# A linear-attention and mixture-of-experts layer on eight cores: a second load queue, products and spreads in another order, and broadcasts issued two at a time

## The chip, the cores and the metric

One Trainium2 chip, all 8 cores. Each core has its own engines: PE (TensorE), DVE (VectorE), ACT (ScalarE), POOL (GpSimd) and SP (SyncE), which here only issues transfers. Core c owns 512 tokens, half of a batch row of 1024; the other half is "other" in what follows. The cores exchange nothing. The metric is the device time of the slowest core in microseconds.

## The reference, cut to what matters

x is (4, 1024, 128) in float32. All is computed in float32 or in pairs of rounded parts that give about its precision.

```python
# attention on layernorm(x), 16 heads of 8
qf = elu(q) + 1; kf = elu(k) + 1
denom = sum(qf * sum(kf, over tokens), over head dim) + 1e-6
x = x + ((qf @ (kf^T v)) / denom) @ wo.T + bo
# 8 experts of 256, the two best of each token, on layernorm(x)
logits = x @ router_w.T; probs = softmax(top_k(logits, 2))
y_e = gelu(x @ w1_e.T + b1_e) @ w2_e.T + b2_e
x = x + sum over e of y_e * combine[:, e]
```

## The kernel before

The kernel is one program with an order written out by hand for each engine, and a semaphore for each hand-over.

**Loads.** SP issues all eight loads in a row (L203 to L210): x of the own tokens, x of the other tokens, wk, w_attn (q, v, o), smalls (router, biases, wo), x transposed, w1, w2 (1 MB each).

**Attention.** PE first runs 10 spare products (`keep_busy`, 20 passes), then transposes x of the other tokens (L641), makes wkc (the centred wk, L647), k of the other tokens (k_other, L654), transposes the scaled xs of the own tokens (L660), makes wqv (L664, L665) and the router product (L667), k of the own tokens (k_own, L672), q (L675), and sums kf^T xs over all tokens (L683). DVE takes statistics (L420 to L428), POOL computes rstd and shift from them (L263 to L268); ACT and DVE scale two tiles of xs each (L330, L434). woc, the output weight times [center | router], is L700. Then come ksum (L702), kvT (L703), the denominators (L710), the output weights (L723, L724, copied to w_both by ACT, L361), and for each half of the tokens the reciprocals: DVE (L480), ACT repeats them over columns (L356), PE transposes them (`spread_reciprocals`, L717), DVE scales qs (L487). `residual(j)` (L679) starts the sum of tile j in PSUM, `attention(h)` (L730) ends it for two tiles. x1T (L747) is the same sum transposed.

**Second layernorm and routing.** DVE takes statistics of tiles 0 and 2 (L492), ACT squares tiles 1 and 3 (L368) and takes both square roots (L375); xn2 is made by DVE and ACT (L504, L380). DVE finds the two best experts (L556 to L577), ACT takes a tanh of half the gap (L405), DVE makes `combine` (L582), PE transposes it (L775), DVE halves it into combineT (L586).

**Broadcasts.** SP stores combineT to DRAM (L214), waits for it, and issues eight broadcasts (L218): row e, 2 KB, to all 128 partitions, 256 KB each, one semaphore per expert.

**Experts.** w1, w2 and the activations are split into an upper part (rounded to f32r) and a lower part. For a chunk of 128 hidden units PE makes three products into a PSUM bank (L759, L760, L763), ACT the Gelu twice (upper L400, whole L401), DVE the lower part (`lo`, L536), which also frees the bank. `output_products(n)` (L794, L795, L798) makes y of an expert two experts behind; `weigh(n)` on DVE (L593) waits for broadcast n and scales it; POOL adds six of them (L311), DVE the last (L620, L601). SP stores the output in two halves (L223). The first product of hidden(6,1) waits for `lo` of (4,0), by `wait_h_bank`. The last expert's y is in two halves, weighings 7 and 8. POOL makes the parts of w1 (L283, L285) and of w2 (L291, L293), ACT the upper parts 0 and 1 of w2 (L319).

```python
for e in range(E):
    rows = combine_dram[e * OWN:(e + 1) * OWN, :].rearrange("(o j) p -> o (j p)", o=1)
    sp.dma_start(combine_all[:, e, :], rows.broadcast_to([P, HW])).then_inc(comb_in[e], 16)
```

## Time and profile before

| | |
|---|---|
| median of three runs | 51.34 us (51.20 to 51.42) |
| the profiled execution | 51.79 us |
| its span, slowest core (7) | 50.0 us; the cores: 48.5 to 50.0 |
| PE busy | 43.1 us (86%) |
| DVE busy | 32.6 us (65%) |
| ACT busy | 32.7 us (65%) |
| POOL busy | 30.4 us (61%) |
| DMA | 5.66 MB, in two blocks: 2.5 to 13 us and 29 to 40 us |

Times in rows count from the start of the core's span. The execution's own time is longer than the span, since it also holds what lies before the first and behind the last instruction. PE's end of an instruction is modelled and overlaps the next, so the starts tell more than the durations. A broad look: PE is busy nearly throughout; the loads fill the first quarter; the broadcasts run under the experts' products. Other engines stand idle for parts of the time and their idle time alone says nothing.

### The profile page before, as it was taken

To read this page: it belongs to the slowest core of one execution; us is meant where nothing else is said; L and a number is where in the kernel's file an instruction comes from. 1 tells how busy PE (TensorE), PEld (TensorE's weight loads), DVE (VectorE), ACT (ScalarE), POOL (GpSimd) and SP (SyncE) were. 2 spreads that over 40 slices of the span, in tenths; PEclk is the share of its full clock that TensorE was granted. 3 is DMA by queue.
4 is the path that set the end of the run, shared out by engine and by line. 5 is a ranking of instruction groups with operands and counts; after the bars stand their busy time and mean duration, and the time that the engine had idled before them with its cause. 6 is when DMAs were issued, how large, how long until landed. Compare 5 with 4: busy or idle time off the path is not lost.

```text
span 50.0 us, 824 instructions; the slowest of 8 cores (48.5 to 50.0 us)
## 1 busy us (share of the span) xinstructions
PE 43.1 (86%) x243; PEld 36.5 (73%) x243; DVE 32.6 (65%) x98; ACT 32.7 (65%) x66; POOL 30.4 (61%) x57
## 2 busy tenths in 40 slices
PE   2999999999999979779999999999986999997000
PEld 2999999987889967179948778788745788786000
DVE  0006974693845258779977555659079999999820
ACT  3600148559586497695799999999999959700000
POOL 5890388999999999991039980004609965964000
PEclk9999999999999999999999999999999999999975
DMA  0099799999300000000000015599999400000032
GB/s 0 20 310 284 176 262 339 354 321 354 164 0 13 7 0 0 0 0 0 0 7 9 4 33 89 75 203 175 266 290 382 184 2 0 0 0 0 0 116 94
DMA packets 2645, 5.66 MB, mean 113 GB/s; under 512 B 304, under 2 KB 976, under 8 KB 2384
## 3 DMA queue, kind: packets, MB, share of 16 engines
q1 hardware_dynamic: 2640, 5.61, 38.4%
q8 instruction: 2, 0.03, 0.3%
q14 instruction: 3, 0.02, 0.1%
HBM read 5.33 MB, written 0.28 MB: 112 GB/s over the span
## 4 chain that ended last, share of the span: by engine, by line
PE 40%; DMA 19%; DVE 18%; issue 8%; ACT 8%; SPq 1%; DVEq 0%; ACTq 0%
DMA combine_all<-combine_dram 16%; PE bank L632 12%; DVE hidden_lo L536 8%; DVE weighted_y L593 7%; PE bank L683 4%; DMA combine_dram<-combineT 3%; PE bank L710 2%; PE bank L672 2%; PE bank L759 2%; PE bank L654 2%; PE bank L675 2%; PE bank L641 2%; PE bank L679 2%; DVE acc L620 1%; ACT hidden_hi L400 1%
## 5 line engine op out<-in xcount | busy, mean ns | idle before, releaser
L400 ACT ACTIVATE hidden_hi<-bank,smalls_sb 128x512 fp32r<-128x512 f32 x16 | 12.3, 769 | 1.4 <-PE bank L763 1.4
L311 POOL TENSOR_TENSOR acc<-acc,weighted_y 128x512 f32<-128x512 f32 x6 | 7.7, 1291 | 8.0 <-DVE weighted_y L593 7.9
L536 DVE TENSOR_TENSOR hidden_lo<-bank,hidden_hi 128x512 fp32r<-128x512 f32 x16 | 10.7, 684 | 2.4 <-ACT bank L401 2.3
L401 ACT ACTIVATE bank<-bank,smalls_sb 128x512 f32<-128x512 f32 x16 | 11.9, 746 | 0.0
L759 PE MATMUL bank<-xn_hi,w_hi 128*128 128x512 f32 (+1 forms) x20 | 7.4, 371 | 1.2 <-DVE hidden_lo L536 0.6
L593 DVE SCALAR_TENSOR_TENSOR weighted_y<-bank,smalls_sb,combine_all 128x512 f32<-128x512 f32 (+1 forms) x9 | 6.1, 686 | 2.1 <-DMA combine_all<-combine_dram 2.1
L632 PE MATMUL bank<-one 128*128 128x128 f32 x30 | 6.4, 394 | 1.0 <-DVE one L415 1.0
L760 PE MATMUL bank<-xn_hi,w_lo 128*128 128x512 f32 (+1 forms) x20 | 7.0, 349 | 0.0
L763 PE MATMUL bank<-xn_lo,w_hi 128*128 128x512 f32 (+1 forms) x20 | 6.8, 348 | 0.0
L632 PEld LDWEIGHTS bank<-one 128*128 128x128 f32 x30 | 6.1, 303 | 1.0 <-DVE one L415 1.0
L794 PE MATMUL bank<-hidden_hi,w_hi 128*128 128x512 f32 (+1 forms) x18 | 6.6, 371 | 0.0
L795 PE MATMUL bank<-hidden_hi,w_lo 128*128 128x512 f32 (+1 forms) x18 | 6.6, 370 | 0.0
L759 PEld LDWEIGHTS bank<-xn_hi,w_hi 128*128 128x128 f32 x20 | 3.8, 188 | 2.3 <-DVE hidden_lo L536 1.1
L285 POOL TENSOR_TENSOR w_lo<-w_sb,w_hi 128x512 fp32r<-128x512 f32 x4 | 5.1, 1269 | 0.3
L798 PE MATMUL bank<-hidden_lo,w_hi 128*128 128x512 f32 (+1 forms) x18 | 5.2, 370 | 0.0
L293 POOL TENSOR_TENSOR w_lo<-w_sb,w_hi 128x512 fp32r<-128x512 f32 x4 | 5.1, 1286 | 0.2
L763 PEld LDWEIGHTS bank<-xn_lo,w_hi 128*128 128x128 f32 x20 | 3.7, 188 | 0.6
L760 PEld LDWEIGHTS bank<-xn_hi,w_lo 128*128 128x128 f32 x20 | 3.8, 189 | 0.4
L794 PEld LDWEIGHTS bank<-hidden_hi,w_hi 128*128 128x128 f32 x18 | 3.4, 188 | 0.7
L420 DVE BATCH_NORM_STATS2 parts<-x_sb 128x6 f32<-128x128 f32 x8 | 1.7, 280 | 3.3 <-DMA x_sb<-x_tok 3.3
L795 PEld LDWEIGHTS bank<-hidden_hi,w_lo 128*128 128x128 f32 x18 | 3.4, 188 | 0.7
L798 PEld LDWEIGHTS bank<-hidden_lo,w_hi 128*128 128x128 f32 x18 | 3.3, 189 | 0.7
(132 smaller groups left out, 76.8 us busy)
## 6 DMA issues: line engine op xcount, KB each, us to landing
combine_all<-combine_dram SPq DMA_DIRECT2D x8, 256.0 KB, 8.6
w_sb<-w1T SPq DMA_DIRECT2D x1, 1024.0 KB, 7.9
w_sb<-w2T SPq DMA_DIRECT2D x1, 1024.0 KB, 10.1
x_sb<-x_tok SPq DMA_DIRECT2D x2, 256.0 KB, 3.5
xT_sb<-xT SPq DMA_DIRECT2D x1, 256.0 KB, 5.5
out<-acc SPq DMA_DIRECT2D x2, 128.0 KB, 1.7
w_attn_sb<-w_attn SPq DMA_DIRECT2D x1, 192.0 KB, 4.0
smalls_sb<-smalls SPq DMA_DIRECT2D x1, 80.0 KB, 4.4
```

Source lines behind the costliest of these rows:

```text
L311: g.tensor_tensor(acc[:, :], acc[:, :], weighted_y[:, e, :], ALU.add).then_inc(s["added"], 1)
L400: A.activation(hidden_hi[:, i % SPLITS, c, :], h[:, :], ACT.Gelu, bias=smalls_sb[:, k:k + 1]).then_inc(s["hi_done"], 1)
L401: A.activation(h[:, :], h[:, :], ACT.Gelu, bias=smalls_sb[:, k:k + 1]).then_inc(s["gelu_done"], 1)
L536: V.tensor_tensor(hidden_lo[:, i % SPLITS, c, :], h_ps[n][:, :], hidden_hi[:, i % SPLITS, c, :].bitcast(F32), ALU.subtract)\
L593: V.scalar_tensor_tensor(weighted_y[:, e, t], y_ps[n][:, t], smalls_sb[:, B2 + e:B2 + e + 1], combine_all[:, e, t], ALU.add, ALU.mult).the ...
L632: T.matmul(spare[:, 0:P], one[:, :].broadcast_to([P, P]), one[:, :].broadcast_to([P, P]), start=True, stop=True)
L759: T.matmul(dst, w1_hi[:, chunk(i, c)], xn2_hi[:, t], start=True, stop=False)
L760: T.matmul(dst, w1_lo[:, chunk(i, c)], xn2_hi[:, t], start=False, stop=False)
L763: return T.matmul(h_ps[nth(i, c)][:, t], w1_hi[:, chunk(i, c)], xn2_lo[:, t], start=False, stop=True)
L794: T.matmul(dst, w2_hi[:, chunk(i, c)], hidden_hi[:, i % SPLITS, c, t], start=(c == 0), stop=False)
L795: T.matmul(dst, w2_lo[:, chunk(i, c)], hidden_hi[:, i % SPLITS, c, t], start=False, stop=False)
L798: last = T.matmul(dst, w2_hi[:, chunk(i, c)], hidden_lo[:, i % SPLITS, c, t], start=False, stop=(c == FC - 1))
```

## The change

- ACT issues the loads of x of the other tokens and of w_attn at its start; SP issues the other six.
- SP waits for broadcast e-2 before it issues broadcast e.
- PE makes wkc ahead of the transpositions of x, wqv and the router product ahead of k_other, woc ahead of the transpositions of xs, and runs one spare product less. ACT copies wkc first; DVE copies wqv and the router columns ahead of its xs, and woc ahead of kf_own.
- Output weights come straight behind the denominators, then the spread of the first reciprocals, residual 0, the spread of the second, residual 1, attention of the first half, residuals 2 and 3, attention of the second half. ACT repeats both reciprocals ahead of w_both.
- POOL makes all four upper parts of w2; part 0 comes ahead of part 3 of w1, parts 1 to 3 after `combine`.
- The tanh comes between the upper and the whole Gelu of chunk (0, 0). DVE makes `combine` ahead of the second start of the sum, and the first `lo` behind combineT.

```diff
--- before.py
+++ after.py
@@ -39,6 +39,7 @@
     SPLITS = 5
     AHEAD = 2
     COMBINE_AT = 2
+    COMBINE_LOADS = 2
     W_PARTS = 4
     WARM = 10
 
@@ -201,9 +202,7 @@
         def _(sp):
             half = OWN * D
             sp.dma_start(x_sb[:, 0:OWN, :].rearrange("p j d -> p (j d)"), x_tok[:, 0:half]).then_inc(s["x_own_in"], 16)
-            sp.dma_start(x_sb[:, OWN:TILES, :].rearrange("p j d -> p (j d)"), x_tok[:, half:2 * half]).then_inc(s["x_other_in"], 16)
             sp.dma_start(wk_sb[:, :], wkT).then_inc(s["wk_in"], 16)
-            sp.dma_start(w_attn_sb[:, :], w_attn).then_inc(s["w_attn_in"], 16)
             sp.dma_start(smalls_sb[:, :], smalls).then_inc(s["small_in"], 16)
             sp.dma_start(xT_sb[:, :], xT[:, 0:HW]).then_inc(s["xT_own_in"], 16)
             sp.dma_start(w1_sb[:, :], w1T).then_inc(s["w1_in"], 16)
@@ -214,6 +213,8 @@
             sp.dma_start(combine_dram, combineT[:, :]).then_inc(s["comb_stored"], 16)
             sp.wait_ge(s["comb_stored"], 16)
             for e in range(E):
+                if e >= COMBINE_LOADS:
+                    sp.wait_ge(comb_in[e - COMBINE_LOADS], 16)
                 rows = combine_dram[e * OWN:(e + 1) * OWN, :].rearrange("(o j) p -> o (j p)", o=1)
                 sp.dma_start(combine_all[:, e, :], rows.broadcast_to([P, HW])).then_inc(comb_in[e], 16)
 
@@ -285,22 +286,23 @@
                 g.tensor_tensor(w1_lo[:, part(n)], w1_sb[:, part(n)], w1_hi[:, part(n)].bitcast(F32), ALU.subtract)\
                     .then_inc(s["w1_lo_done"], 1)
 
-            def w2_lower(n, own_upper):
-                if own_upper:
-                    pool.wait_ge(s["w2_in"], 16)
-                    g.tensor_copy(w2_hi[:, part(n)], w2_sb[:, part(n)]).then_inc(w2_hi_done[n], 1)
+            def w2_parts(n):
+                pool.wait_ge(s["w2_in"], 16)
+                g.tensor_copy(w2_hi[:, part(n)], w2_sb[:, part(n)]).then_inc(w2_hi_done[n], 1)
                 pool.wait_ge(w2_hi_done[n], 1)
                 g.tensor_tensor(w2_lo[:, part(n)], w2_sb[:, part(n)], w2_hi[:, part(n)].bitcast(F32), ALU.subtract)\
                     .then_inc(s["w2_lo_done"], 1)
 
-            for n in range(W_PARTS):
-                w1_parts(n)
-            w2_lower(0, False)
-            w2_lower(1, False)
+            w1_parts(0)
+            w1_parts(1)
+            w1_parts(2)
+            w2_parts(0)
+            w1_parts(3)
 
             pool.wait_ge(s["combine_done"], 1)
-            w2_lower(2, True)
-            w2_lower(3, True)
+            w2_parts(1)
+            w2_parts(2)
+            w2_parts(3)
 
             for e in range(POOL_ADDS):
                 pool.wait_ge(s["weighed"], e + 1)
@@ -314,16 +316,16 @@
         def _(act):
             A = nc.scalar
 
-            def w2_upper(n):
-                act.wait_ge(s["w2_in"], 16)
-                A.activation(w2_hi[:, part(n)], w2_sb[:, part(n)], ACT.Copy).then_inc(w2_hi_done[n], 1)
+            half = OWN * D
+            act.dma_start(x_sb[:, OWN:TILES, :].rearrange("p j d -> p (j d)"), x_tok[:, half:2 * half]).then_inc(s["x_other_in"], 16)
+            act.dma_start(w_attn_sb[:, :], w_attn).then_inc(s["w_attn_in"], 16)
+
+            act.wait_ge(s["wkc_ps_done"], 1)
+            A.activation(wkc[:, :], wkc_ps, ACT.Copy).then_inc(s["wkc_done"], 1)
 
             for h in range(2):
                 act.wait_ge(s["xT_other_ps_done"], h + 1)
                 A.activation(xT_other[:, cols(2 * h, 2)], xT_other_ps[h][:, PAIR], ACT.Copy).then_inc(s["xT_other_done"], 1)
-
-            act.wait_ge(s["wkc_ps_done"], 1)
-            A.activation(wkc[:, :], wkc_ps, ACT.Copy).then_inc(s["wkc_done"], 1)
 
             act.wait_ge(s["shift_done"], 1)
             for j in pairs[0]:
@@ -357,11 +359,9 @@
                              rden[:, heads].unsqueeze(2).broadcast_to([P, OWN // 2 * NH, DH]), ACT.Copy).then_inc(s["rden_rows_done"], 1)
 
             reciprocal_columns(0)
+            reciprocal_columns(1)
             act.wait_ge(s["w_ps_done"], 2)
             A.activation(w_both[:, :], w_ps, ACT.Copy).then_inc(s["w_done"], 1)
-            reciprocal_columns(1)
-            w2_upper(0)
-            w2_upper(1)
 
             def square(j):
                 act.wait_ge(s["x1_ps_done"], j + 1)
@@ -398,13 +398,12 @@
                 if i >= SPLITS:
                     act.wait_ge(s["y_done"], i - SPLITS + 1)
                 A.activation(hidden_hi[:, i % SPLITS, c, :], h[:, :], ACT.Gelu, bias=smalls_sb[:, k:k + 1]).then_inc(s["hi_done"], 1)
+                if i == 0 and c == 0:
+                    act.wait_ge(s["gaps_done"], 1)
+                    A.activation(tanh_gaps[:, :, :], gaps[:, :, :], ACT.Tanh, scale=0.5).then_inc(s["tanh_done"], 1)
                 A.activation(h[:, :], h[:, :], ACT.Gelu, bias=smalls_sb[:, k:k + 1]).then_inc(s["gelu_done"], 1)
 
-            gelu_hi_then_whole(0, 0)
-            act.wait_ge(s["gaps_done"], 1)
-            A.activation(tanh_gaps[:, :, :], gaps[:, :, :], ACT.Tanh, scale=0.5).then_inc(s["tanh_done"], 1)
-            gelu_hi_then_whole(0, 1)
-            for i in range(1, E):
+            for i in range(E):
                 for c in range(FC):
                     gelu_hi_then_whole(i, c)
 
@@ -429,6 +428,10 @@
 
 
 
+            dve.wait_ge(s["wqv_ps_done"], 1)
+            V.tensor_copy(wqv[:, :], wqv_ps).then_inc(s["wqv_done"], 1)
+            dve.wait_ge(s["router_ps_done"], 1)
+            V.tensor_copy(center[:, D:D + E], router_ps).then_inc(s["router_done"], 1)
             dve.wait_ge(s["shift_done"], 1)
             for j in pairs[1]:
                 last = V.tensor_scalar(xs[:, j, :], x_sb[:, j, :], rstd1[:, j:j + 1], shift[:, j:j + 1], ALU.mult, ALU.add)
@@ -439,8 +442,6 @@
                 dve.wait_ge(s["k_other_ps_done"], h + 1)
                 V.tensor_tensor(k_other[:, t, :], k_other_ps[h][:, PAIR].rearrange("p (j d) -> p j d", d=D),
                                 rstd1[:, OWN + 2 * h:OWN + 2 * h + 2].unsqueeze(2).broadcast_to([P, 2, D]), ALU.mult).then_inc(s["k_other_done"], 1)
-            dve.wait_ge(s["wqv_ps_done"], 1)
-            V.tensor_copy(wqv[:, :], wqv_ps).then_inc(s["wqv_done"], 1)
             for h in range(2):
                 t = slice(2 * h, 2 * h + 2)
                 dve.wait_ge(s["k_other_done"], h + 1)
@@ -455,22 +456,21 @@
 
             for h in range(2):
                 key_features(exp_other_ps[h][:, PAIR], 1, h, "exp_k_other", "k_other_pos", h + 1, "kf_other_done")
+            dve.wait_ge(s["woc_ps_done"], 1)
+            V.tensor_copy(woc[:, :], woc_ps).then_inc(s["woc_done"], 1)
             for h in range(2):
                 key_features(exp_own_ps[:, cols(2 * h, 2)], 0, h, "exp_k_own", "k_own_pos", 1, "kf_own_done")
-            dve.wait_ge(s["router_ps_done"], 1)
-            V.tensor_copy(center[:, D:D + E], router_ps).then_inc(s["router_done"], 1)
             dve.wait_ge(s["exp_q_done"], 1)
             dve.wait_ge(s["q_pos_done"], 1)
             V.scalar_tensor_tensor(qfT[:, :], exp_q_ps[:, :], 1.0, q_pos[:, :], ALU.min, ALU.add).then_inc(s["qf_done"], 1)
 
-            dve.wait_ge(s["woc_ps_done"], 1)
-            V.tensor_copy(woc[:, :], woc_ps).then_inc(s["woc_done"], 1)
             dve.wait_ge(s["ksum_done"], 1)
             dve.wait_ge(s["masks"], 2)
             V.tensor_tensor(ksum_heads[:, :], ksum_ps, head_of[:, :], ALU.mult).then_inc(s["ksum_heads_done"], 1)
 
             dve.wait_ge(s["kvT_ps_done"], 1)
             V.tensor_tensor(kvT_heads[:, :], kvT_ps, head_mask[:, :], ALU.mult).then_inc(s["kvT_done"], 1)
+
 
             def heads(h):
                 return slice(h * OWN // 2 * NH, (h + 1) * OWN // 2 * NH)
@@ -576,12 +576,11 @@
             after(keys)
             selected = step(V.tensor_tensor(chosen[:, :, :], order[:, :, :], over_experts(key8[:, :, 1:2]), ALU.is_ge))
 
-            start_of_sum(1)
             after(selected)
             dve.wait_ge(s["tanh_done"], 1)
             V.scalar_tensor_tensor(combine[:, :, :].rearrange("p e j -> p j e"), tanh_gaps[:, :, :], 1.0, chosen[:, :, :],
                                    ALU.add, ALU.mult).then_inc(s["combine_done"], 1)
-            lo(0, 0)
+            start_of_sum(1)
             dve.wait_ge(s["combT_ps_done"], 1)
             V.tensor_scalar(combineT[:, :], combT_ps, 0.5, None, ALU.mult).then_inc(s["combT_done"], 1)
 
@@ -600,6 +599,7 @@
                 dve.wait_ge(s["added"], E - 1)
                 V.tensor_tensor(acc[:, t], acc[:, t], weighted_y[:, E - 1, t], ALU.add).then_inc(s["summed"], 1)
 
+            lo(0, 0)
             lo(0, 1)
             lo(1, 0)
             lo(1, 1)
@@ -634,6 +634,11 @@
             pe.wait_ge(s["one_set"], 1)
             keep_busy(WARM, bank[7])
 
+            pe.wait_ge(s["wk_in"], 16)
+            pe.wait_ge(s["consts"], 3)
+            T.matmul(wkc_ps, center[:, 0:D], wk_sb[:, 0:D], start=True, stop=True).then_inc(s["wkc_ps_done"], 1)
+            keep_busy(2, bank[7])
+
             pe.wait_ge(s["consts"], 4)
             pe.wait_ge(s["x_other_in"], 16)
             for h in range(2):
@@ -642,10 +647,11 @@
                 last.then_inc(s["xT_other_ps_done"], 1)
             keep_busy(2, bank[7])
 
-            pe.wait_ge(s["wk_in"], 16)
-            pe.wait_ge(s["consts"], 3)
-            T.matmul(wkc_ps, center[:, 0:D], wk_sb[:, 0:D], start=True, stop=True).then_inc(s["wkc_ps_done"], 1)
-            keep_busy(3, bank[7])
+            pe.wait_ge(s["w_attn_in"], 16)
+            T.matmul(wqv_ps[:, cols(0)], center[:, 0:D], w_attn_sb[:, 0:D], start=True, stop=True)
+            T.matmul(wqv_ps[:, cols(1)], center[:, 0:D], w_attn_sb[:, D:2 * D], start=True, stop=True).then_inc(s["wqv_ps_done"], 1)
+            pe.wait_ge(s["small_in"], 16)
+            T.matmul(router_ps, center[:, 0:D], smalls_sb[:, ROUTER:ROUTER + E], start=True, stop=True).then_inc(s["router_ps_done"], 1)
 
             pe.wait_ge(s["wkc_done"], 1)
             for h in range(2):
@@ -653,18 +659,14 @@
                 for j in pairs[h]:
                     last = T.matmul(k_other_ps[h][:, cols(j % 2)], xT_other[:, cols(j)], wkc[:, :], start=True, stop=True)
                 last.then_inc(s["k_other_ps_done"], 1)
+            pe.wait_ge(s["router_done"], 1)
+            T.matmul(woc_ps, wo_sb, center[:, :], start=True, stop=True).then_inc(s["woc_ps_done"], 1)
 
             for h, scaled in enumerate(("xs_act", "xs_dve")):
                 pe.wait_ge(s[scaled], 1)
                 for j in pairs[h]:
                     last = T.transpose(xsT_ps[h][:, cols(j % 2)], xs[:, j, :], ident[:, :])
                 last.then_inc(s["xsT_ps_done"], 1)
-
-            pe.wait_ge(s["w_attn_in"], 16)
-            T.matmul(wqv_ps[:, cols(0)], center[:, 0:D], w_attn_sb[:, 0:D], start=True, stop=True)
-            T.matmul(wqv_ps[:, cols(1)], center[:, 0:D], w_attn_sb[:, D:2 * D], start=True, stop=True).then_inc(s["wqv_ps_done"], 1)
-            pe.wait_ge(s["small_in"], 16)
-            T.matmul(router_ps, center[:, 0:D], smalls_sb[:, ROUTER:ROUTER + E], start=True, stop=True).then_inc(s["router_ps_done"], 1)
 
             for h in range(2):
                 pe.wait_ge(s["xsT_done"], h + 1)
@@ -696,8 +698,6 @@
                 T.matmul(den_ps[d], ones[:, :], eps_spread[:, :], start=True, stop=False)
 
 
-            pe.wait_ge(s["router_done"], 1)
-            T.matmul(woc_ps, wo_sb, center[:, :], start=True, stop=True).then_inc(s["woc_ps_done"], 1)
             pe.wait_ge(s["knT_done"], 1)
             T.matmul(ksum_ps, knT[:, :], ones[:, 0:NH], start=True, stop=True).then_inc(s["ksum_done"], 1)
             T.matmul(kvT_ps, wqv[:, cols(1)], knT[:, :], start=True, stop=True).then_inc(s["kvT_ps_done"], 1)
@@ -731,17 +731,17 @@
 
             denominators(0)
             denominators(1)
+            pe.wait_ge(s["kvT_done"], 1)
+            output_weights()
+            spread_reciprocals(0)
             pe.wait_ge(s["x_boT_done"], 1)
             residual(0)
+            spread_reciprocals(1)
             residual(1)
-            pe.wait_ge(s["kvT_done"], 1)
-            output_weights()
-            residual(2)
-            spread_reciprocals(0)
-            spread_reciprocals(1)
-            residual(3)
             pe.wait_ge(s["w_done"], 1)
             attention(0)
+            residual(2)
+            residual(3)
             attention(1)
 
             T.matmul(x1T_ps[:, :], w_both[:, 0:D], qsT[:, :], start=True, stop=True).then_inc(s["x1T_ps_done"], 1)
```

## Rows read from the trace of the kernel before

**Rows 1.** Spans and mean granted clock of the cores.

```profile
core 2: 49.4 us, clock 0.981
...
core 7: 50.0 us, clock 0.980
```

**Rows 2.** Timeline of SP, core 7: start us, us, engine, line, operation, tiles, count.

```profile
1.23 0.42 SPq L204 DMA_DIRECT2D x_sb<-x_tok  x1
...
28.00 4.56 SPq L218 DMA_DIRECT2D combine_all<-combine_dram  x8
```

**Rows 3.** The chain that ended last: start us, us, what.

```profile
14.25 0.31 PE bank L700 x2
...
28.38 8.16 DMA combine_all<-combine_dram
```

**Rows 4.** Timeline of DVE, core 7; in brackets idle time before and its releaser.

```profile
25.55 0.22 DVE L582 SCALAR_TENSOR_TENSOR combine<-tanh_gaps,chosen 128x32 f32<-128x32 f32 x1 [0.32 <-ACT tanh_gaps L405]
...
26.26 0.27 DVE L586 TENSOR_SCALAR combineT<-bank 32x128 f32<-32x128 f32 x1
...
36.56 0.75 DVE L593 SCALAR_TENSOR_TENSOR weighted_y<-bank,smalls_sb,combine_all 128x512 f32<-128x512 f32 x1 [1.57 <-DMA combine_all<-combine_dram]
...
44.66 1.19 DVE L593 SCALAR_TENSOR_TENSOR weighted_y<-bank,smalls_sb,combine_all 128x512 f32<-128x512 f32 x2
...
47.40 0.42 DVE L601 TENSOR_TENSOR acc<-acc,weighted_y 128x256 f32<-128x256 f32 x1
```

**Rows 5.** Timeline of PE, core 7.

```profile
5.40 1.06 PE L641 MATMUL bank<-ident,x_sb 128*128 128x128 f32 x4
...
9.88 1.14 PE L672 MATMUL bank<-wkc,xsT 128*128 128x128 f32 x8
...
16.01 0.71 PE L679 MATMUL bank<-center,x_boT 128*128 128x136 f32 x4
...
18.47 1.18 PE L730 MATMUL bank<-w_both,qsT 128*128 128x136 f32 x8
...
25.32 0.40 PE L763 MATMUL bank<-xn_lo,w_hi 128*128 128x512 f32 x1
25.82 0.29 PE L775 MATMUL bank<-ident,combine 128*32 128x128 f32 x1
...
37.97 0.50 PE L759 MATMUL bank<-xn_hi,w_hi 128*128 128x512 f32 x1 [0.64 <-DVE hidden_lo L536]
```

**Rows 6.** Timeline of DVE, core 3.

```profile
25.81 0.27 DVE L586 TENSOR_SCALAR combineT<-bank 32x128 f32<-32x128 f32 x1
...
46.05 0.42 DVE L601 TENSOR_TENSOR acc<-acc,weighted_y 128x256 f32<-128x256 f32 x1
```

**Rows 7.** Timeline of ACT, core 7.

```profile
9.27 0.66 ACT L335 ACTIVATE xsT<-bank 128x256 f32<-128x256 f32 x2 [0.74 <-PE bank L660]
...
16.14 0.42 ACT L356 ACTIVATE rden_rows<-rden 128x256 f32<-128x256 f32 x1 [0.43 <-DVE rden L480]
...
17.50 0.41 ACT L356 ACTIVATE rden_rows<-rden 128x256 f32<-128x256 f32 x1
...
19.79 0.26 ACT L368 ACTIVATE squares<-bank 128x128 f32<-128x128 f32 x1
...
25.22 0.23 ACT L405 ACTIVATE tanh_gaps<-gaps 128x32 f32<-128x32 f32 x1
```

**Rows 8.** DMA issues on the page: KB each, median us from issue to landing.

```profile
x_sb<-x_tok SPq DMA_DIRECT2D x2, 256.0 KB, 3.5
...
smalls_sb<-smalls SPq DMA_DIRECT2D x1, 80.0 KB, 4.4
```

**Rows 9.** The tile wk_sb, core 1: issue to landing of the load of wk.

```profile
DMA to landing us min/median/max: 4.6/4.6/4.6
```

**Rows 10.** The tile combine_all, core 1: issue to landing of the eight broadcasts.

```profile
DMA to landing us min/median/max: 3.7/7.4/8.0
```

**Rows 11.** The tile combine_all, core 7: the same.

```profile
DMA to landing us min/median/max: 5.6/8.6/9.0
```

## The prediction

> **What bounds the kernel now.** I read the spans of the cores first, then the chain that ended last, then the timelines of the engines around each edit.
>
> The slowest core takes 50.0 us, core 2 takes 49.4 [rows 1]. The executed program took 51.79 us, so 1.8 us lie outside the span. On the slowest core the chain runs through PE until the routing, then the store of the combine weights and the eight broadcasts: SP issues the first at 28.00 [rows 2], and the chain stays in these transfers for 8.16 us [rows 3]. What they hold up is small. VectorE sat idle 1.57 us for broadcast 1, weighed y1 at 36.56, and only then [rows 4] split hidden(4,0); the PSUM bank that this split frees is wanted by the first product of hidden(6,1), so PE idled 0.64 us and started it at 37.97 [rows 5]. What the stall costs I take from another core: core 3, whose broadcasts came in time, needed 46.05 - 25.81 = 20.24 us from combineT to its last addition [rows 6]; core 7 needed 47.40 - 26.26 = 21.14 [rows 4]. The stall is worth **0.90 us**, on this core. After it PE paces experts at 12 products each, ACT and DVE have room.
>
> **Early part: two load queues, products moved.** From 5.40 to k_own at 9.88 PE ran without a gap [rows 5]. Its passes there, counted in the code (an f32 product is two, a transposition one): 4 transpositions, 4 spare, 2 wkc, 6 spare, 8 k_other, 4 xsT, 4 wqv, 2 router: 34. Of after: 2 wkc, 4 spare, 4 transpositions, 4 spare, 4 wqv, 2 router, 8 k_other, 2 woc, 4 xsT: 34 again. So nothing is won ahead of k_own. What is lost: wqv and router no longer stand between the xsT transpositions and k_own, and there they hid ACT's copy of xsT. That copy ran from 9.27, 0.66 us for both halves [rows 7]. The transpositions now stand at passes 31 to 34 instead of 25 to 28, six passes of 0.11 less the copy's own lag: the first half is copied at about 10.2, and k_own starts there, 0.3 us later. woc leaves its place at 14.25, where its two passes held up ksum for 0.31 us [rows 3], while VectorE's copy of it held back the masking of ksum. That pays the 0.3 back. On VectorE the copies of wqv and router now stand ahead of xs(2,3), k_other and all behind these; k_other moves by about 0.6, but its exponent on ACT must only be done by exp(k_own) at 11.3, which I put at 11.15: covered, with 0.15 to spare; if the cover goes, each tenth counts in full.
>
> The loads: each half of x took 3.5 us from issue to landing [rows 8]; x_other was issued at 1.23 [rows 2], 0.44 behind x_own. It now leaves beside x_own; as the bytes of both travel together, x_own can land later, by 0 to 0.44 us if both then land when x_other did, and 0.6 if more comes between. PE doesn't need x_other before its 20 warming passes end at 5.40 [rows 5], so an earlier x_other gains nothing. wk is now wanted at 5.40, ahead of the transpositions: issued at 1.23 it lands by 5.8 at the latest (4.6 us on core 1 [rows 9]), which would cost that core 0.4 us. Smalls (4.4 us [rows 8]), issued at the third place of SP's queue, 1.70, land at about 6.1 and are wanted at 8.1: covered. Bounds for the part: -0.1 to +0.6; I take **+0.1**, near the covered end, since both late links (x_own's statistics and k_other) run into work that has some slack.
> The Trainium skill, "DMA: Bandwidth & Descriptors", section "Issuing engines are not separate DMA queues", says that transfers started on several engines run on the same 16 DMA engines and interleave, so that only issue time is saved. By that rule x_own pays for x_other's earlier start, which is rival C below; by the issue times alone the part would be +0.0.
>
> **Middle part: reciprocals behind the output weights.** Denominators end where the first residual began, 16.01 [rows 5]. Output weights now come at once: four passes of 0.11 to 0.12, done at 16.62. The first reciprocal rows are copied by ACT at 16.14 to 16.56, so they are spread at 16.6 and not behind residuals 0 to 2; the second rows, at 17.50 behind w_both before, follow at 16.6 to 17.0 [rows 7]. VectorE scales qs(0) at 17.1 to 17.5 and qs(1) at 17.5 to 17.95. Attention(0) starts at 17.6, residuals 2 and 3 fill 18.05 to 18.5, attention(1) starts at 18.5 and its last tile is done at 19.14. Before, all eight passes began at 18.47 [rows 5] and ended at 18.47 + 8 x 0.115 + 0.25 = 19.64. ACT's second square moves from 19.79 [rows 7] to 19.18; VectorE's statistics of tile 2 limit the other branch: from about 18.95, as against 19.45, so its rstd and xn2 come 0.5 us earlier. Both branches are waited for: the gain is the smaller, about **0.54** with the wait of PE behind x1T's two passes (end at 19.84, xn2 transposed at 20.05 instead of 20.6). Bounds 0.3 to 0.6. The removed ACT casts of w2 lay beside attention; POOL has their work now, four pairs of 1.9 us less what it did before, and w2 parts 1 to 3 end about 31, when y2 first wants part 1 (done at 27): no cost. w1 part 3, now behind w2 part 0, is ready at 22 and wanted after 36.
>
> **Routing.** Tanh ran at 25.22 behind a whole Gelu of 0.57 [rows 7]; VectorE waited 0.32 us for it and made combine at 25.55 [rows 4]. Ahead of that Gelu it runs at 24.65, combine is ready at 25.14, and PE's transposition needs no wait: it comes at 25.55, where product 25.32 ends, instead of 25.82 [rows 5]. That is **0.27 us** for PE and for combineT. lo(0,0) goes behind combineT and ends at about 26.75, PE wants it at 27.3: hidden. The added tanh delays the Gelu of (0,0) by 0.15, with the same cover.
>
> **Broadcasts, two at a time.** SP now waits for broadcast e-2 before issuing e; behind that wait stand the later broadcasts and the output store, which is far. With the shifts above the first leaves at 28.00 - 0.54 + 0.1 - 0.27 = 27.3. Call L the time from an issue to its landing; broadcasts 6 and 7 land at 27.45 + 4L and 0.65 later. They are wanted at the last pair of weighings, 44.66 before [rows 4], less 0.54 - 0.1 + 0.27 + 0.90 = 43.05. So L may be up to 3.90 us. Broadcast 1 must land by about 35.5 less 0.7: L up to 7.0. The trace has L with all eight outstanding: the first took 3.7 us on core 1, 5.6 on core 7 [rows 10, 11], broadcast 1 on core 7 some 8.2 (28.4 to 36.5 [rows 2, 4]); and 3.5 for a 256 KB load among others [rows 8]. Bounds 3.0 to 5.6, the first in its queue at its worst (8.2 stood among seven others); I take 3.5, since the load is the nearest case with little ahead of it in its queue, and from 30 us on the eight issues themselves compete with the first transfers, which the waits end. Then nothing waits: **0.90** is won on core 7.
>
> **Sum** on core 7: -0.54 - 0.27 - 0.90 + 0.1 = -1.61, to 48.4. Core 2 (49.4 [rows 1]), which I count without the stall, goes to 49.4 - 0.71 = 48.7 and becomes the slowest. 50.0 - 48.7 = 1.3 us are won by the slowest core. The profiled execution, 51.79, stands 0.45 above the median of 51.34; I take the same microseconds off both: 50.5 and **50.0**.
>
> **Rivals.**
> A, the forecast: 50.0, between 49.5 and 50.5, chance 0.45.
> B, holding the others back does nothing for the first pair, which stands first in its queue anyway: broadcast 1 takes its 8.2 us, over the 7.0. For it: that, and the first landing of 3.7 us on one core and 5.6 on another with the same queue [rows 10, 11], so something outside the queue delays it. Against it: nothing but the later ones and their issues separates this case from a load's 3.5 us [rows 8]. Then 0.90 stays on core 7: 50.0 - 0.71 = 49.3, median 50.6. Chance 0.17.
> C, loads by two queues cost: x_own 0.6 later, statistics, rstd, xs and k_other late with it, the cover of 0.15 gone: +0.5 on every core: 50.5 and up. Chance 0.17.
> D, the chain of waits becomes the bound, the case on the slow side: L above 3.9 makes VectorE wait for broadcasts 6 and 7 at the end, 4 us per us of L. From L = (44.66 - 27.45)/4 = 4.30 the kernel is slower than before; at 4.6 the last pair lands at 45.85, 1.2 us later than it was weighed: 52.5. For it: 5.6 on core 7. Against it: that value was taken with eight outstanding on each core. Chance 0.12.
> E, several of these at once, or the middle gain swallowed by a later wait: no change, 51.3, chance 0.09.
>
> **Range and chances.** Half a per cent, 0.26 us, is what a measurement tells from no change. A, B and C lie below 51.1. Faster 0.79, same 0.10, slower 0.11 (most of D). The range takes in A to C, the lower end of the middle bound, and combinations of B and C (51.2): 49.4 to 51.2, leaving out D and part of E.
>
> **What would show it.** Right: square(3) about 0.6 earlier, combine no longer waits on tanh behind a Gelu, no idle of PE at hidden(6,1), weighings waiting on no broadcast, broadcasts landing within 3.9 us. Wrong: DVE idle for combine_all at weighings 2, 4 or 6 (D) or at 1 (B); PE idle for wk or x statistics that start after 4.6 (C); PE idle ahead of k_own of over 0.5.

## Result and the profile after

The changed kernel takes 54.2 us (median of 4 runs, 53.46 to 55.46) where the kernel before takes 51.34 (51.2 to 51.42). A program on all eight cores has a second, slower state, in which cores of a die are granted less clock: the ratio of 1.0433 (95% interval 1.0383 to 1.0484) compares the executions outside it, 53.46 and 53.64 us of this kernel, and on the chips of most experiments below nearly all executions are in it, those of the kernel before too (53.1 to 53.5 us). The forecast was 50.0, so not only the size but the sign was wrong. The profiled execution took 53.46 us, its span on the slowest core 51.6; that is 1.67 above the profiled execution of before (51.79), and the working below is made against these two. The median rose by 2.86: other executions than the profiled one lost more, and in them too single cores stand out (52.9 us beside 48.3, 50.2 and 48.8 on the same die), as core 7 does below. I read the spans of the cores first, against [rows 1]:

```profile
core 0: 49.4 us, clock 0.997
core 1: 50.1 us, clock 1.000
core 2: 50.0 us, clock 0.998
core 3: 49.1 us, clock 0.982
core 4: 51.3 us, clock 1.000
core 5: 48.8 us, clock 0.994
core 6: 47.9 us, clock 1.000
core 7: 51.6 us, clock 0.967
```

Before, the cores lay within 1.5 us of each other. Now they lie 3.7 apart, and core 6 ends 1.1 us earlier than it did. Something helps every core and something else hurts some of them by a varying amount. The waits of core 7 (engine, tile and line, what was waited for: us in total, times, longest) and the start of its chain say where:

```profile
DVE parts L419 <- DMA x_sb<-x_tok: 5.8, 1, 5.8
PE bank L639 <- DMA wk_sb<-wkT: 2.2, 1, 2.2
```

```profile
1.23 5.97 DMA wk_sb<-wkT
...
26.84 0.69 ACT hidden_hi L400
27.64 0.55 ACT bank L404
28.19 0.61 ACT hidden_hi L400
```

The chain, whose largest DMA share used to be the combine broadcasts, now starts with the load of wk, and from 26.84 to about 43.8 it runs through ScalarE's Gelus. The timeline of PE on core 7 up to the own keys, with core 1 and core 4 behind it:

```profile
0.97 4.08 PE L632 MATMUL bank<-one 128*128 128x128 f32 x20 [0.97 <-DVE one L414]
7.24 0.49 PE L639 MATMUL bank<-wk_sb,center 128*128 128x128 f32 x2 [2.18 <-DMA wk_sb<-wkT]
7.57 0.90 PE L632 MATMUL bank<-one 128*128 128x128 f32 x4
8.26 1.06 PE L646 MATMUL bank<-ident,x_sb 128*128 128x128 f32 x4
...
13.19 1.16 PE L674 MATMUL bank<-wkc,xsT 128*128 128x128 f32 x8 [0.25 <-ACT xsT L337]
```

```profile
0.97 4.63 PE L632 MATMUL bank<-one 128*128 128x128 f32 x20 [0.97 <-DVE one L414]
7.27 0.49 PE L639 MATMUL bank<-wk_sb,center 128*128 128x128 f32 x2 [1.66 <-DMA wk_sb<-wkT]
...
8.04 0.60 PE L646 MATMUL bank<-ident,x_sb 128*128 128x128 f32 x4
...
11.58 1.16 PE L674 MATMUL bank<-wkc,xsT 128*128 128x128 f32 x8 [0.26 <-ACT xsT L337]
```

```profile
0.98 4.63 PE L632 MATMUL bank<-one 128*128 128x128 f32 x20 [0.98 <-DVE one L414]
6.70 0.80 PE L639 MATMUL bank<-wk_sb,center 128*128 128x128 f32 x2 [1.09 <-DMA wk_sb<-wkT]
7.29 1.06 PE L632 MATMUL bank<-one 128*128 128x128 f32 x4
...
12.86 1.16 PE L674 MATMUL bank<-wkc,xsT 128*128 128x128 f32 x8 [0.25 <-ACT xsT L337]
```

Cores 7 and 1 get wk at the same time, 7.20 and 7.23, yet the own keys start at 13.19 on one and at 11.58 on the other. Read four passes of one kind (L646): 1.06 us on core 7, 0.60 on core 1. The stretches of core 7 (window, wall time, PE busy and count, granted clock, DMA share, GB/s) name the difference:

```profile
7.00:8.00 1.00, 0.76 (x5) 0.87 0.96 275
8.00:9.00 1.00, 1.00 (x7) 0.50 1.07 365
...
10.00:11.00 1.00, 1.00 (x7) 0.50 1.01 320
11.00:12.00 1.00, 1.00 (x11) 0.92 1.05 352
```

The granted clock fell to 0.50, which is the 1.2 GHz level, after PE had waited 2.18 us for wk, and came back to 2.4 GHz only near 11. Seven passes a microsecond instead of eleven. On core 4 the column reads 1.00 throughout, but four passes take 1.06 us there too: its warming passes had run at the slow rate to their end at 5.61 (20 in 4.63 us, 0.23 each), and so did all that followed the wait of 1.09 us, until about 10.5. Core 1 warmed as slowly and came back from 1.66 us of waiting at the full rate. Counted from the landing of wk, the own keys start 4.35 us later on cores 0 to 3 and 5, 5.99 on core 7 and 6.20 on core 4. Against the full rate the clock costs **1.64 us**.
The Trainium skill, "TensorE: Matmul & The Clock Gate", section "HAM oscillation — how this bites in real kernels", describes a kernel whose PE waits for a transfer in every round of its loop and starts each next round at the lower clock. The trace of core 7 agrees in kind (2.18 us of waiting, then 1.64 us lost), though the waits that the page describes are longer, about 3 to 5 us.

Now the late stages of core 7, timeline of DVE, against [rows 4], and of ACT, against [rows 7]:

```profile
27.74 0.22 DVE L581 SCALAR_TENSOR_TENSOR combine<-tanh_gaps,chosen 128x32 f32<-128x32 f32 x1
28.63 0.28 DVE L585 TENSOR_SCALAR combineT<-bank 32x128 f32<-32x128 f32 x1 [0.36 <-PE bank L775]
...
37.02 0.74 DVE L592 SCALAR_TENSOR_TENSOR weighted_y<-bank,smalls_sb,combine_all 128x512 f32<-128x512 f32 x1
...
49.07 0.42 DVE L600 TENSOR_TENSOR acc<-acc,weighted_y 128x256 f32<-128x256 f32 x1
```

```profile
22.52 0.28 ACT L368 ACTIVATE squares<-bank 128x128 f32<-128x128 f32 x1 [0.17 <-PE bank L730]
```

```profile
combine_all<-combine_dram SPq DMA_DIRECT2D x8, 256.0 KB, 3.4
x_sb<-x_tok ACTq DMA_DIRECT2D x1, 256.0 KB, 6.1
x_sb<-x_tok SPq DMA_DIRECT2D x1, 256.0 KB, 5.9
```

(The last fence is the page's list of DMA issues, median us to landing.) VectorE of core 7 waits for no broadcast any more; they land in 3.4 us (only core 2 still loses 0.6 us to them). But each half of x takes 5.9 and 6.1 us, where it took 3.5 [rows 8]. Split at four events, on core 7, before and after:

| stretch of core 7 | before | after | difference | forecast |
|---|---|---|---|---|
| start to own keys | 9.88 | 13.19 | +3.31 | +0.4 |
| own keys to first expert product | 11.73 | 11.20 | -0.53 | -0.85 |
| first expert product to combineT | 4.65 | 4.25 | -0.40 | -0.27 |
| combineT to last addition | 21.14 | 20.44 | -0.70 | -0.90 |
| sum | 47.40 | 49.07 | +1.67 | -1.61 |

(The forecast put 0.3 and the part's 0.1 ahead of the own keys, and behind them 0.54 for the middle and 0.31 for woc's move.) The second stretch is 11.20 on every core. So three parts gained 1.63 us, and the first lost twice that.

### The profile page after: what moved, and what is told of

The parts are those of the page before. It is cut to its first block, busy times and chain, and to the rows that moved or that the text cites. A ratio compares the mean times of both kernels' runs of the same rounds, so it can differ in the third digit from the quotient of the medians.

```text
span 51.6 us, 820 instructions; the slowest of 8 cores (47.9 to 51.6 us)
## 1 busy us (share of the span) xinstructions
PE 43.5 (84%) x241; PEld 36.9 (71%) x241; DVE 32.6 (63%) x98; ACT 31.8 (62%) x64; POOL 31.7 (61%) x59
## 4 chain that ended last, share of the span: by engine, by line
PE 36%; ACT 32%; DMA 12%; DVE 8%; issue 5%; ACTq 1%; SPq 1%; DVEq 0%
ACT hidden_hi L400 17%; ACT bank L404 13%; DMA wk_sb<-wkT 12%; DVE weighted_y L592 4%; PE bank L685 4%; PE bank L632 3%; PE bank L674 2%; PE bank L730 2%; PE bank L710 2%; PE bank L660 2%; DVE hidden_lo L536 2%; PE bank L759 2%; PE bank L681 2%; PE bank L677 2%; PE bank L747 2%
## 5 line engine op out<-in xcount | busy, mean ns | idle before, releaser
L400 ACT ACTIVATE hidden_hi<-bank,smalls_sb 128x512 fp32r<-128x512 f32 x16 | 12.8, 797 | 0.8 <-PE bank L763 0.8
L404 ACT ACTIVATE bank<-bank,smalls_sb 128x512 f32<-128x512 f32 x16 | 12.4, 774 | 0.0
L632 PEld LDWEIGHTS bank<-one 128*128 128x128 f32 x28 | 5.6, 298 | 1.0 <-DVE one L414 1.0
L264 POOL TENSOR_TENSOR rstd<-var_eps,minus_half 128x4 f32<-128x4 f32 x2 | 2.1, 1028 | 4.5 <-DVE var_eps L427 4.5
L291 POOL CAST w_hi<-w_sb 128x512 fp32r<-128x512 f32 x4 | 2.5, 614 | 3.5 <-DVE combine L581 3.5
```

Of the source, the lines that this page charges most:

```text
L400: A.activation(hidden_hi[:, i % SPLITS, c, :], h[:, :], ACT.Gelu, bias=smalls_sb[:, k:k + 1]).then_inc(s["hi_done"], 1)
L404: A.activation(h[:, :], h[:, :], ACT.Gelu, bias=smalls_sb[:, k:k + 1]).then_inc(s["gelu_done"], 1)
L632: T.matmul(spare[:, 0:P], one[:, :].broadcast_to([P, P]), one[:, :].broadcast_to([P, P]), start=True, stop=True)
```

## Experiments

The result left three suspects: the new order, which hangs PE on wk; the second load queue, which delays the first; and the hold on the broadcasts, which looks harmless above but may not be in general. Against the order stood that the loads might simply be late whatever PE asks for first. The runs were made on other chips than the result, and each kernel is compared with the kernel before on its own chip. Where no interval stands, a difference is one of medians of 5 to 9 executions, and the traces carry the argument.

**The whole change on one queue.** The two loads back in SP's old order, the rest of the change kept:

```diff
-            act.dma_start(x_sb[:, OWN:TILES, :]...)
-            act.dma_start(w_attn_sb[:, :], w_attn)...
+            sp.dma_start(x_sb[:, OWN:TILES, :]...)
+            sp.dma_start(w_attn_sb[:, :], w_attn)...
```

> The changed kernel, but all eight loads issued by SP in the order of before; everything else of the change stays. Theory 1 (the second load queue delays x_own and wk, and all else of the change gains): x_own lands at 3.9 to 4.2 us as before on every core, no statistics start after 4.5, and the time falls from 54.2 to about 50.0 to 50.5, faster than before. Rival 2 (asking for wk ahead of the transpositions is the fault, whatever the queue): wk still lands at 5.2 to 6.3, PE idles 0 to 0.9 us before wkc, and some core's clock falls; then 51 to 52. Rival 3 (the second queue is harmless and the run-to-run state of the loads did it): no change from 54.2.

55.34 us (52.39 to 56.47), before 53.54 (53.05 to 54.54): not rescued in the median, though two of the six executions (52.39 and 53.38) are as fast as the kernel before. Of what I expected, the waits and the lower clock of rival 2 came, its 51 to 52 us did not. x_own lands at 3.5 to 4.5 again, but wk, now wanted first, lands anywhere from 5.05 to 7.47. PE on core 1:

```profile
0.97 4.52 PE L631 MATMUL bank<-one 128*128 128x128 f32 x20 [0.97 <-DVE one L413]
7.51 0.49 PE L638 MATMUL bank<-wk_sb,center 128*128 128x128 f32 x2 [2.02 <-DMA wk_sb<-wkT]
...
8.78 1.07 PE L631 MATMUL bank<-one 128*128 128x128 f32 x4
...
13.45 1.16 PE L673 MATMUL bank<-wkc,xsT 128*128 128x128 f32 x8 [0.26 <-ACT xsT L336]
```

The same wait and the same slow passes, without a second queue: in this trace the new order suffices to put own keys at 13.45. How much of the 1.8 us is the order's the time doesn't tell, since the hold on the broadcasts is still in this kernel, and one of its cores (6) waits for them, 1.0 us in all.

**The two queues alone**, on the kernel before:

```diff
-            sp.dma_start(x_sb[:, OWN:TILES, :]...)
-            sp.dma_start(w_attn_sb[:, :], w_attn)...
+            act.dma_start(x_sb[:, OWN:TILES, :]...)
+            act.dma_start(w_attn_sb[:, :], w_attn)...
```

> The kernel before, with x_other and w_attn issued by ACT and nothing else changed. Theory 1: x_own lands 0.5 to 2.5 us later on some cores, statistics and POOL's rstd with it; PE's order of before asks for x_other first, so it idles after the warming passes until x_other is there, and the clock falls in part: 52.5 to 54. Rival 2 (the order of PE's products is the fault): within 0.5 of 51.3.

54.46 (53.92 to 54.84), 0.9 above before. x_own lands at 4.06 to 6.05 (3.46 to 4.19 in the trace of before), and the own keys start 5.26 us behind it on six of the eight cores: 11.31 on the latest of them. So the queues cost by themselves, through x_own.

**Two broadcasts at a time, alone:**

```diff
             for e in range(E):
+                if e >= 2:
+                    sp.wait_ge(comb_in[e - 2], 16)
```

> The kernel before with broadcasts two at a time and nothing else changed. Issue to landing about 3.4 us (4.1 at most) as in the changed kernel, no weighing waits, the PE idle of 0.64 us at hidden(6,1) is gone: -0.5 to -0.9 us, 50.4 to 50.8. Rival (in unprofiled runs the stall is smaller than in the profiled one, or the last pair comes late): 51.2 to 51.5.

56.23 (54.92 to 56.51), where I expected a gain: 2.7 slower, the dearest single part. The profile is of the fastest execution (54.92). On its core 3 the eight broadcasts take 4.7, 6.8, 3.7, 4.5, 3.9, 4.9, 4.9 and 3.2 us, two at a time, and combineT to the last addition takes 23.65 us, against 21.9 on its neighbours. This is rival D.

**Spreads and attention alone:** reciprocals repeated, spread and used in the new order, nothing else.

```diff
             reciprocal_columns(0)
+            reciprocal_columns(1)
...
-            reciprocal_columns(1)
```

> The kernel before with the output weights, spreads, residuals and attention in the order of after, and ACT's two reciprocal copies together; ACT's two w2 casts stay where they were. By the trace of after: 0.5 us from the denominators to the first expert product are saved, so 50.8; the broadcast stall stays. Rival (the w2 casts on ACT now delay the first square): the gain shrinks to 0.1 or 0.2, since square(1) is then ready while a cast of 0.6 us runs: 51.2.

53.0 (52.64 to 54.43), before 53.54: 0.54 faster. Own keys to the first expert product: 11.31 instead of 11.74 on the cores with full clock. The middle part is worth 0.43 us; woc's move is the other 0.10 of the 0.53 above.

**All late parts, with eight and with two broadcasts at a time.** The kernel before with the new middle, POOL's new share and the new routing order; early part and queue as before.

```diff
+                if i == 0 and c == 0:
+                    act.wait_ge(s["gaps_done"], 1)
+                    A.activation(tanh_gaps[:, :, :], gaps[:, :, :], ACT.Tanh, scale=0.5)...
...
-            lo(0, 0)
             dve.wait_ge(s["combT_ps_done"], 1)
```

> The kernel before with the later edits of the change only: output weights, spreads and attention reordered, both reciprocal copies ahead of w_both, w2's upper parts on POOL, tanh between the two Gelus, combine ahead of the start of the sum, first lo behind combineT. Loads and early products as before, eight broadcasts at once. By the trace of after, k_own to the first expert product falls from 11.74 to 11.31 or less (one f32 product woc keeps its old place, so 0.1 is missing), from there to combineT from 4.65 to 4.25: 0.5 to 0.8 us less, ratio 0.985 to 0.99. Rival (the late part waits for ACT's Gelus and for broadcasts that are no earlier): the gain is taken back by the broadcast wait, ratio 0.995 to 1.0.

> The same with broadcasts two at a time. Theory 1 (the hold is harmless, issue to landing 3.4 us): equal to the run beside it or 0.3 to 0.9 faster where that one's weighing 1 waits. Rival D (the chain of waits decides where a transfer takes over 4 us in a round): slower than the run beside it by 0.5 to 2.5 us, with weighings 3, 5 or 7 waiting for their broadcasts on some core, since the run of two at a time alone had landings of 4.5 to 6.8 us on one core and lost 1.7 us there.

Eight: 52.9 (52.68 to 53.14), before 53.47 (52.85 to 53.97). First expert product to combineT takes 4.25 on the cores with full clock, as in the changed kernel. Two: four of the six executions took 54.38 to 55.47; two more took 106 and 144 us, and what happened in these stays open. Its profile, timeline of DVE on core 7:

```profile
33.95 0.75 DVE L588 SCALAR_TENSOR_TENSOR weighted_y<-bank,smalls_sb,combine_all 128x512 f32<-128x512 f32 x1 [0.30 <-DMA combine_all<-combine_dram]
...
36.68 0.75 DVE L588 SCALAR_TENSOR_TENSOR weighted_y<-bank,smalls_sb,combine_all 128x512 f32<-128x512 f32 x1 [1.38 <-DMA combine_all<-combine_dram]
...
44.36 0.75 DVE L588 SCALAR_TENSOR_TENSOR weighted_y<-bank,smalls_sb,combine_all 128x512 f32<-128x512 f32 x1 [1.59 <-DMA combine_all<-combine_dram]
...
48.42 0.48 DVE L588 SCALAR_TENSOR_TENSOR weighted_y<-bank,smalls_sb,combine_all 128x256 f32<-128x256 f32 x1 [2.05 <-DMA combine_all<-combine_dram]
```

and what is told of the tile combine_all there:

```profile
DMA to landing us min/median/max: 4.0/4.6/6.6
```

Now VectorE waits at the weighings of the chain, 5.7 us in five waits; combineT to the last addition takes 25.29 us on core 7 and 24.62 on core 6, against 20.47 and 20.44 on cores 4 and 5 beside them. So the hold is paid by the cores whose transfers are slow, and by them dearly.

**wkc first, alone,** one queue:

```diff
+            pe.wait_ge(s["wk_in"], 16)
+            pe.wait_ge(s["consts"], 3)
+            T.matmul(wkc_ps, center[:, 0:D], wk_sb[:, 0:D], ...)
+            keep_busy(2, bank[7])
+
             pe.wait_ge(s["consts"], 4)
             pe.wait_ge(s["x_other_in"], 16)
```

> The kernel before with wkc (and ACT's copy of it) ahead of the transpositions of x, nothing else; loads on one queue. Theory 2 (asking for wk first exposes its landing): k_own starts as before, 9.2 to 9.9, on cores where wk lands by 5.6, and later by the lateness elsewhere; where wk lands over a microsecond after the warming passes the clock falls and k_own comes 2 to 3.5 us late. As wk landed at 5.05 to 7.5 in six profiles, the slowest core loses 0.5 to 3 us: ratio 1.01 to 1.05. Rival (only the queue is at fault): within 0.5%.

53.86 (53.6 to 55.7), before 53.47: 0.39 slower. Own keys start 3.84 us behind wk on six cores; core 7, whose wk landed at 6.83, starts them at 10.68. That is less than the 0.5 to 3 us that I expected: no core lost the clock in the profiled execution (53.6 us), though four waited 1.0 to 1.3 us. One of the eight executions took 55.7, with one core at 54.0 us beside three of its die at 49.8 to 50.0; it has no trace.

**The changed kernel with x asked for first:** transpositions of x ahead of wkc on PE, the copies alike on ACT, both queues kept.

```diff
+            pe.wait_ge(s["consts"], 4)
+            pe.wait_ge(s["x_other_in"], 16)
...
             pe.wait_ge(s["wk_in"], 16)
```

> The changed kernel, loads on two queues, but PE transposes x of the other tokens before it makes wkc (ACT's copies in the same order); all else as changed. If x_own's late landing by the shared bytes is the main loss, k_own still starts at 10 to 12 and the time is 53 to 54; if the wait for wk with the fall of the clock is, k_own starts at 9.8 to 11 and the time falls to 51.5 to 52.5.

53.28 (52.87 to 54.68), against 53.47 of before. Own keys at 9.45 to 11.29, and no core waits for wk. The gains of the late parts are there, and the queues' delay of x_own (up to 6.20) eats nearly all of them. So undoing the early demand for wk brings the changed kernel back to the kernel before, where undoing the second queue did not (55.34): the order is the larger part of the loss.

**The changed kernel again, with eight at once, and with longer warming:**

```diff
-    COMBINE_LOADS = 2
+    COMBINE_LOADS = 8
...
-    WARM = 10
+    WARM = 14
```

> The changed kernel itself, as the yardstick on the chip of the experiments, where the kernel before took 53.5 us. 54.2 stood against 51.34 on the first chip, +2.9; one queue instead of two gave 55.3, x of the other tokens asked first 53.3, so I expect 55 to 56.5, with some core's k_own at 12 to 13.5.

> The changed kernel with all eight broadcasts issued at once. Holding two at a time cost 2.2 us in the kernel with the late parts only. Theory D (the chain of waits costs by itself): 1 to 2 us less than the changed kernel. Rival (the cores that come late by their loads are not those that wait for broadcasts, and late cores find the memory free): 0 to 0.5 less, because the slowest core is one whose k_own came at 12 to 13 and whose broadcasts took 3.4 us each.

> The changed kernel with 14 warming products instead of 10, so that PE stays busy to about 7.0 us, when wk has landed on nearly every core, and doesn't lose the clock. Cores whose wk came by 5.5 lose up to 1.5 us, the late ones keep 0.11 us a pass: if the fall of the clock is a good part of the loss, no core has k_own after 11.5 and the slowest core gains 1 to 1.7 us. If only the wait itself is, nothing is gained.

On one chip, before 53.11 (52.61 to 54.03): changed again 55.28 (54.78 to 56.45), eight at once 55.7 (54.84 to 56.64), longer warming 53.9 (53.06 to 55.41). The hold can't be told from no hold here, although alone it costs 2.7: in the profile of the result the cores come to their broadcasts spread over 3.8 us (26.60 on core 6 to 30.38 on core 7), before over 0.6, and every broadcast of core 7 lands in 3.3 to 3.8. That the spreading is why is only argued. Nor do the parts add up: the order alone cost 0.39 and the queues 0.9, the late parts gain 0.57, 0.7 in all where the whole loses 2.2. Longer warming takes back 1.4 of these 2.2 us, so much of the rest is the clock, which no core lost in the profile of the order alone; the sum isn't closed. PE on its core 1:

```profile
0.98 5.93 PE L632 MATMUL bank<-one 128*128 128x128 f32 x28 [0.98 <-DVE one L414]
7.13 0.49 PE L639 MATMUL bank<-wk_sb,center 128*128 128x128 f32 x2 [0.22 <-DMA wk_sb<-wkT]
...
8.34 0.61 PE L632 MATMUL bank<-one 128*128 128x128 f32 x4
...
11.44 1.16 PE L674 MATMUL bank<-wkc,xsT 128*128 128x128 f32 x8 [0.26 <-ACT xsT L337]
```

wk nearly as late as on core 7 above (7.09 against 7.20), but four warming passes take 0.61 us and the own keys start 4.35 behind it. On all eight cores none starts them after 11.54; in the same chip's repeat of the changed kernel they start as late as 13.84, 5.98 behind wk (7.86). The latest wk differs by 0.67 between the two profiles, the rest of the 2.3, 1.63, is the clock: only filler was added.

**Four at a time,** late parts and old early part:

```diff
+                if e >= 4:
+                    sp.wait_ge(comb_in[e - 4], 16)
```

> The late parts only, four broadcasts at a time. If D is a matter of the window (with W transfers open, eight take 8/W round trips; at W = 2 a round trip over 3.9 us is late, at W = 4 one over about 8), no weighing after the second waits and the time is that of eight at once, 52.9; if holding back the last four lets the first pair land sooner, 52.4 to 52.7. If any wait on a landing costs, 53.5 or more.

52.71 (52.44 to 52.89), before 53.11: the loss of two at a time is gone.

**Which load on the second queue does the harm?** Kernel before, one load moved to ACT in each:

```diff
-            sp.dma_start(w_attn_sb[:, :], w_attn)...
+            act.dma_start(w_attn_sb[:, :], w_attn)...
```

```diff
-            sp.dma_start(x_sb[:, OWN:TILES, :]...)
+            act.dma_start(x_sb[:, OWN:TILES, :]...)
```

> The kernel before with only w_attn issued by ACT, at 0.8 us. If a second queue as such delays the first (its issues, its turns), x_own lands at 4.8 to 6.2 on half the cores and k_own starts 5.1 to 5.3 us behind it: +0.7 to +1 us. If what counts is that x_other's 256 KB travel beside x_own, w_attn's 192 KB do three quarters of it: x_own at 4.5 to 5.5 on half the cores, +0.5. If it is x_other alone: x_own at 3.5 to 4.4, no change.

> The kernel before with only x_other issued by ACT. Both theories of sharing want x_own later, at 4.2 to 6.1, its landing within 0.2 us of x_other's on the cores where it is late, as with both transfers on ACT; +0.7 to +1 us. If x_own lands at 3.5 to 4.4, w_attn was at fault.

w_attn alone: 54.38, ratio 1.0299 (1.0214 to 1.0384). x_other alone: 53.28, ratio 1.0114 (1.0027 to 1.02). Timeline of DVE, core 2 of the second, where it starts on x_own:

```profile
6.07 0.87 DVE L421 BATCH_NORM_STATS2 parts<-x_sb 128x6 f32<-128x128 f32 x4 [5.15 <-DMA x_sb<-x_tok]
```

x_own lands at 4.17 to 6.05 there, at 4.38 to 5.77 with only w_attn moved. For the landing of x_own it doesn't matter which load goes beside it: it lands within 0.2 us of the other queue's first load (4.38 and 4.56 on the best core, 5.77 and 5.94 on the worst), and both up to 2 us later than x_own did alone. That w_attn costs 1.1 us more than x_other in the medians is open: I expected the reverse, and the two profiled executions took the same time (53.66 and 53.6).

**The best version, with an interval:** late parts with eight and with four at a time, more rounds.

> The late parts with eight broadcasts at once, beside the next on one chip. Ratio to before 0.985 to 0.992, as 52.9 against 53.47.

> The late parts with four at a time. If the window of four lets the first pair land sooner and the trace's landings of 5.2 us after the first are what stalled weighing 1, this is 0.1 to 0.4 us below eight at once; if the waits cost anything, it is above it. On record before: 52.71 against 53.11 on another chip.

Eight: 51.94 (51.42 to 52.45, 12 runs), ratio 0.9859 (0.9817 to 0.9902). Four: 51.8 (51.46 to 52.02), ratio 0.9873 (0.981 to 0.9936). Both are 1.3 to 1.4% faster than the kernel before, 52.68 on this chip, and don't differ from each other.

## Why the prediction was wrong

**Early part, +0.1 (bounds -0.1 to +0.6): the step that failed, three times over.** Measured +3.3 on core 7, +3.5 on core 4, and a gain of 0.4 on core 6, whose loads came in time.
- *"wk lands by 5.8 at the latest."* It landed at 4.86 to 7.23. The 4.6 us of [rows 9] were the longest of the eight cores, but of one execution; from issue to landing wk took up to 6.0 in the changed kernel, 6.6 in its repeat and 5.8 on one queue. With the old order core 7 wanted wk only at 7.07 (row below), and on cores 1 and 5 of that trace the weight load already waited 0.3 us for it. The move took 7.07 - 5.40 = 1.67 us of slack from this load and put PE behind it: on core 7 wkc starts at 7.24, 1.84 us late.
- *The clock.* The working took each pass of PE at 0.11 us, though its own row of [rows 5] shows four in 1.06 us on core 7 at 5.40. That core ran slowly before the change too, to about 7: from 5.40 to the own keys it took 4.48 us, 0.66 more than the 3.82 of core 0. After the change it lost 1.64. So the clock adds 1.64 - 0.66 = 0.98 us, and 1.84 + 0.98 + 0.49 for the longer order (see below) is the 3.31 measured. At full rate x_own would have held core 7 next: by an estimate from core 5 of the longer warming, whose own keys start 5.08 us behind x_own, at 6.65 + 5.08 = 11.73, so that 1.46 of the 1.64 came to bear.
- *x_own late by 0 to 0.6, "covered, with 0.15 to spare".* It is late by 0.2 to 2.5 (6.65 on core 7), and on the old kernel the own keys follow x_own 5.26 us behind, one for one, once it is late. Rival C named the mechanism and gave it 0.5. The two queues alone cost 0.9 us, w_attn alone 3%. The rule quoted from the Trainium skill, "DMA: Bandwidth & Descriptors", section "Issuing engines are not separate DMA queues", pointed the right way, transfers interleave and only issue time is saved; the forecast stated it and then priced it at the covered end.

The rows of PE in the kernel before, on core 7 and on core 0, on which the second point rests:

```profile
6.25 0.98 PE L632 MATMUL bank<-one 128*128 128x128 f32 x4
7.07 0.39 PE L647 MATMUL bank<-wk_sb,center 128*128 128x128 f32 x2
```

```profile
5.40 0.72 PE L641 MATMUL bank<-ident,x_sb 128*128 128x128 f32 x4
5.96 0.61 PE L632 MATMUL bank<-one 128*128 128x128 f32 x4
...
9.22 1.14 PE L672 MATMUL bank<-wkc,xsT 128*128 128x128 f32 x8
```

Of what would show it wrong, two signs stood in the list and came: PE idle for wk, x statistics after 4.6. The list took the first for a sign of rival C, but PE waits for wk on one queue too.

**Order ahead of the own keys, +0.3: too small; woc, -0.31: too large.** At the full rate the sequence takes 4.31 us (core 1 above, 7.27 to 11.58) where it took 3.82 (core 0 of before), 0.49 longer, and woc's move gave back 0.10. The forecast's net of nothing was +0.39.

**Middle, -0.54: the mechanism right, the size 0.43,** within its bounds; square(3) came 9.33 behind the own keys (22.52 - 13.19) instead of 9.91 (19.79 [rows 7] - 9.88 [rows 5]).

**Routing, -0.27: right in kind, short by 0.13.** PE's transposition of `combine` came 3.93 us behind the first expert product instead of 4.21, the 0.27 forecast. But combineT followed it by 0.31 instead of 0.44, since `lo(0, 0)` no longer stands before it on VectorE; that was listed as hidden and not counted.

**Broadcast stall, -0.90: right that it goes; its stretch gained 0.70.** L was taken as 3.5 and is 3.4. 0.13 of the missing 0.20 is the start of the stretch, combineT, which now comes 0.13 earlier against PE. Counted from the first Gelu to the last addition, core 7 needs 49.07 - 26.84 = 22.23, 1.1 less than before. So routing and stall together gave 1.10 of the 1.17 forecast. From the first expert product to the last addition core 7 now takes 24.69 us and core 3 of before, without a stall, took 24.88: of the 0.40 of the routing only 0.19 reached the end. The chain there runs through ACT's Gelus, back to back; that they are what took the rest is argued, not tested.

**Rival D was undervalued at 0.12.** Its limit of 4.3 us was sound: with L at 4.0 to 6.6 the chain of holds cost one core 4.8 us. In the changed kernel it didn't decide, but without the early part's spreading it makes a good kernel 1.8 us slower. One L for all cores was the fault: the slowest core sets the time, and in one program L was 3.1 to 3.6 on core 1 and 4.0 to 6.6 on core 7.

**The chances.** Faster had 0.79. The early part's term rested on the landings of one execution. How far they vary from one execution to the next a single trace could not show. But it did show wk taking from 3.4 to 4.6 us over the cores, two cores already waiting for it, and slow passes on core 7, and nothing in the range stood for a later landing or for the clock.

## What to carry to other kernels

Before moving a product ahead, read when its load lands on every core and in more than one execution, and leave room: here the longest of eight landings of one execution (4.6 us) was passed by 1.4 us in the next. A transfer that nobody waits for shows no lateness. Where PE has to wait for it near its start, add the lower clock to the wait, or fill the wait with spare products until the worst landing. A transfer chained to the landing of another is priced by the slowest core's latency times the length of the chain, and a load on a second queue by what the first load loses; take the reorderings that need neither (here 1.4%).

## What was new of the hardware

- A load of 192 KB on ACT's queue beside x_own on SP's made x_own land at 4.4 to 5.8 us, where it lands at 3.5 to 4.2 in the trace of before and at 4.6 at the latest in the other profiles with one queue; with 256 KB beside it, up to 6.05, and with both in the changed kernel up to 6.65. Why both land later than the same bytes in one queue is open.
- The granted clock's column can read 1.00 at the start while PE runs at the slow rate: 20 passes in 4.63 us on cores 1 and 4, 0.23 each where later ones take 0.11. Durations of like passes tell it.
- How long PE waited didn't alone decide on the clock: after 2.12 us core 5 of the changed kernel again had it (four passes in 0.61 us) and core 2 of the one with eight at once had not (0.92, then 1.06); core 4 above did not have it after 1.09.
- Two broadcasts in flight land in about 3.4 us each, against up to 9.0 with eight [rows 11], but on two cores of one run in 4.0 to 6.6 and on one core of another in 3.2 to 6.8. Why these is open.
